# Conv_out loads of half the size in four slots, and a projection one chunk earlier, in a two-layer convolution kernel

**Trace summary.** The page is one execution under the profiler, slowest core; times in us unless marked ns, Lnnn a source line. Parts: engine busy times, 40 slices in busy tenths (PEclk is TensorE's granted clock), DMA queues, the critical chain, the costliest instruction groups (busy, mean ns, idle before and its releaser), DMA issues.

```text
span 4519.9 us, 105047 instructions
## 1 busy us (share of the span) xinstructions
PE 3794.8 (84%) x31008; PEld 2497.6 (55%) x31008; DVE 3274.9 (72%) x5949; ACT 2788.0 (62%) x4521; POOL 1538.9 (34%) x1416
## 2 busy tenths in 40 slices
PE   7799979799797987879979889797897888887962
PEld 4684557545575455754567445673466735566440
DVE  5785679766796767966679567895679955797653
ACT  5677656575575755756657566566656666665730
POOL 1336213371143702446024450335403262132610
PEclk9899999999898999999989999899998999999975
DMA  5369739995499944999459984699847997389949
GB/s 163 114 192 375 252 107 312 327 392 192 124 325 329 384 167 146 328 340 353 162 175 336 352 325 143 208 341 354 294 136 235 334 368 261 119 283 325 380 142 305
DMA packets 736261, 1186.40 MB, mean 262 GB/s; under 512 B 120574, under 2 KB 386223, under 8 KB 735952
## 3 DMA queue, kind: packets, MB, share of 16 engines
q1 hardware_dynamic: 686800, 1144.60, 73.3%
q0 software_dynamic: 49152, 37.87, 3.8%
HBM read 666.27 MB, written 478.15 MB: 253 GB/s over the span
## 4 chain that ended last, share of the span: by engine, by line
PE 29%; issue 26%; POOL 14%; DVE 14%; SPq 7%; DMA 5%; ACT 3%; POOLq 0%; DVEq 0%; ACTq 0%
POOL work L537 13%; PE ps L1322 8%; PE ps L1234 5%; SPq L386 3%; PE ps L1218 3%; DVE work L922 2%; DVE work L773 2%; DMA work<-conv_out 2%; PE ps L1223 2%; PE ps L1241 2%; DMA out<-xr 2%; PE ps L1377 1%; DVE work L927 1%; PE ps L1230 1%; POOL ends L518 1%
## 5 line engine op out<-in xcount | busy, mean ns | idle before, releaser
L1322 PE MATMUL ps<-work,arena 128*128 128x384 f16 x3072 | 1045.2, 340 | 118.7 <-DVE work L927 54.6
L502 POOL DMA_DIRECT2D ends<-arena x384 | 210.2, 550 | 2027.0 <-DVE arena L782 1191.7
L1377 PE MATMUL ps<-work,pwh 128*128 128x512 f16 x3072 | 735.7, 383 | 183.2 <-issue 124.5
L1322 PE MATMUL ps<-work,side 128*128 128x224 f16 x3072 | 805.8, 262 | 2.7 <-ACT side L599 1.3
L1322 PE MATMUL ps<-work,ends 128*128 128x192 f16 x3072 | 763.7, 249 | 0.0
L978 DVE SCALAR_TENSOR_TENSOR yst<-ps,xr 128x512 f32<-128x512 f32 x512 | 329.9, 686 | 547.5 <-PE ps L1377 287.4
L922 DVE TENSOR_TENSOR work<-work,k_mask 128x2304 f16<-128x2304 f16 x512 | 691.8, 1351 | 5.8 <-PE ps L1322 2.0
L1377 PEld LDWEIGHTS ps<-work,pwh 128*128 128x128 f16 x3072 | 284.6, 98 | 607.2 <-issue 305.4
L537 POOL TENSOR_TENSOR work<-arena,work 128x1536 f16<-128x1536 f32 x128 | 425.9, 3329 | 547.1 <-ACT work L648 547.1
L1322 PEld LDWEIGHTS ps<-work,arena 128*128 (+1 forms) x3072 | 442.3, 144 | 254.5 <-issue 229.5
L537 POOL TENSOR_TENSOR work<-work 128x1536 f16<-128x1536 f32 x128 | 433.4, 3386 | 169.4 <-ACT work L648 169.4
(11 more groups left out here) (202 smaller groups left out, 6631.6 us busy)
## 6 DMA issues: line engine op xcount, KB each, us to landing
xr<-in_x SPq DMA_DIRECT2D x512, 512.0 KB, 7.6
block_out<-yst SPq DMA_DIRECT2D x256, 512.0 KB, 6.6
xr<-block_out SPq DMA_DIRECT2D x256, 512.0 KB, 6.0
out<-xr SPq DMA_DIRECT2D x256, 512.0 KB, 5.1
conv_out<-work SPq DMA_DIRECT2D x512, 192.0 KB, 4.8
conv_out<-yst SPq DMA_DIRECT2D x512, 192.0 KB, 4.7
work<-conv_out SPq DMA_DIRECT2D x64, 1536.0 KB, 9.8
arena<-conv_out SPq DMA_DIRECT2D x56, 1536.0 KB, 9.5
```

Of the source, the lines that this page charges most:

```text
L1322: return T.matmul(out, lhs, rhs, start=start, stop=stop, skip_group_check=True)
L1377: mm = T.matmul(ps[2 * g + h][:, :], w[:, q, h * P:(h + 1) * P], parts[d][:, 2 - q if g else q], start=(i == 0 and q == 0), stop=(i == 2 a ...
```

**Timings so far.**

| | before |
|---|---|
| time, median of 3 | 4521.99 us (4521.71 to 4524.83) |
| profiled execution: time, span | 4521.71 us, 4519.9 us |
| PE busy | 3794.8 us (84%) |
| DVE busy | 3274.9 us (72%) |
| ACT busy | 2788.0 us (62%) |
| POOL busy | 1538.9 us (34%) |
| DMA | 1186.40 MB, mean 262 GB/s |

**Task.**

```python
# layer 0
h = einsum('bchw,oc->bohw', x, pw1_w) + pw1_b
mask = top-128 channels by sigmoid(fc2(relu(fc1(mean(h)))))
h = relu(h); offsets = tanh(mean(h) @ off_w.T + off_b)
sel = (h * mask)[:, :128]
for i, ksz in enumerate((3, 5, 7)):            # depthwise, taps scaled and shifted per image
    outs.append(depthwise(sel, base[i] * (1 + scale[i]) + shift[i]))
fused = concatenate(outs, axis=1)              # 3 * 128 channels
x = einsum('bchw,oc->bohw', fused, pw_w[:, :384]) + pw_b + x
# layer 1
x_proj = einsum('bchw,mc->bmhw', x, w_in)      # 16 maps
f = fft2(x_proj); gain from the two strongest directions of |f|
x_enh = ifft2(f * gain).real
return x + einsum('bmhw,cm->bchw', x_enh, w_out)
```

**Modification.** Four things change in phase D. The two slots of conv_out, which held two chunks each, become four that hold one; each has a semaphore of its own, is loaded by a DMA of 768 KB whose contiguous runs in DRAM are 768 bytes instead of 1536, and is freed after its own chunk. The load that is issued ahead of the phase, for 112 of 128 partitions, brings one chunk instead of two. In the slots the data is contiguous per chunk, so the two conversions read without a stride. The projection and what belongs to it come one chunk earlier: TensorE projects the chunk two back, VectorE makes the low part of y right after the block's sum and the collection of the older projection, and ScalarE makes the high part of y ahead of adding the bias to x.

```diff
--- before.py
+++ after.py
@@ -117,7 +117,7 @@
 
         G = ROWS * OUT3
         work3 = sb("work3", [P, 8 * G], F16)
-        gl = [w[:, 0:4 * G].bitcast(F32).rearrange("p (x h f) -> p x h f", x=NTX, h=2) for w in (arena, work3)]
+        gl = [w[:, 2 * G * g:2 * G * (g + 1)].bitcast(F32) for w in (work3, arena) for g in range(2)]
         gh = [work3[:, 4 * G + G * g:4 * G + G * (g + 1)] for g in range(2)]
         glo = [work3[:, 6 * G + G * g:6 * G + G * (g + 1)] for g in range(2)]
         f2 = work3[:, 0:4 * MP].bitcast(F32).rearrange("p (r m u) -> p r m u", r=2, m=M)
@@ -229,7 +229,7 @@
         t_ready = sem("t_ready")
         conv_ready, conv_out = sem("conv_ready"), sem("conv_out")
         g_out = [sem(f"g_out{s}") for s in range(GST)]
-        g_in = [sem(f"g_in{s}") for s in range(2)]
+        g_in = [sem(f"g_in{s}") for s in range(4)]
         g_early = sem("g_early")
         gh_done, glo_done = sem("gh_done"), sem("glo_done")
         yh_done, yl_done = sem("yh_done"), sem("yl_done")
@@ -266,9 +266,6 @@
 
         def hT_tiles(h, ty, w):
             return hT[:, h, 4 * w:4 * w + 4, bass.ds(ty, 1), :, :].rearrange("p x y b c -> p (x y) b c")
-
-        def tiles(ap):
-            return ap.rearrange("p (x f) -> p x f", x=NTX)
 
         def picked(ap, at, *dims):
             return bass.AP(ap.tensor, ap.offset + at, [list(ap.ap[0])] + [list(d) for d in dims])
@@ -408,7 +405,7 @@
                         for s in range(GST):
                             sp.wait_ge(g_out[s], n * GI + 16 * (EARLY // GST + 1))
                             sp.sem_inc(passed["sp"], 1)
-                        sp.dma_start(gl[0][0:EARLY], g_dram[0:EARLY, :, 0, :, :])\
+                        sp.dma_start(gl[0].rearrange("p (x f) -> p x f", x=NTX)[0:EARLY], g_dram[0:EARLY, :, 0, 0, :])\
                             .then_inc(g_early, 16)
                 if mix:
                     mix_group(n, J4 - 1, 3, False, False)
@@ -425,16 +422,15 @@
                 sp.sem_inc(passed["sp"], 1)
 
                 def load_d(j, s):
-                    if s % 2 == 0:
-                        load_g(j, s // 2)
+                    load_g(j, s)
                     load_x(n, 2, j, s)
 
-                def load_g(j, i, free=True):
+                def load_g(j, s, free=True):
                     if free:
-                        sp.wait_ge(glo_done, n * NCH + j * 4 + (2 * i + 2 + C2 - 4))
+                        sp.wait_ge(glo_done, n * NCH + j * 4 + (s + 1 + C2 - 4))
                         sp.sem_inc(passed["sp"], 1)
-                    sp.dma_start(gl[i], g_dram[:, :, bass.ds(j * 2 + i, 1), :, :].rearrange("c x y h f -> c x (y h) f"))\
-                        .then_inc(g_in[i], 16)
+                    sp.dma_start(gl[s].rearrange("p (x f) -> p x f", x=NTX),
+                                 g_dram[:, :, bass.ds(j * 2 + s // 2, 1), s % 2, :].rearrange("c x y f -> c x (y f)")).then_inc(g_in[s], 16)
 
                 def store_y(j, s):
                     sp.wait_ge(x_used, n * XQ + j * 4 + (s + 1 + 2 * NCH + CX))
@@ -442,12 +438,14 @@
                     sp.dma_start(y_dram[:, :, bass.ds((j * 4 + s) * CHUNK, CHUNK)].rearrange("h p x -> p h x"),
                                  yst[s % 2]).then_inc(y_out[s % 2], 16)
 
-                sp.dma_start(gl[0][EARLY:P], g_dram[EARLY:P, :, 0, :, :]).then_inc(g_in[0], 16)
-                for s in range(2):
+                sp.dma_start(gl[0].rearrange("p (x f) -> p x f", x=NTX)[EARLY:P], g_dram[EARLY:P, :, 0, 0, :])\
+                    .then_inc(g_in[0], 16)
+                load_x(n, 2, 0, 0)
+                for s in range(1, 3):
+                    load_g(0, s, False)
                     load_x(n, 2, 0, s)
-                load_g(0, 1, False)
-                for s in range(2, 4):
-                    load_x(n, 2, 0, s)
+                load_g(0, 3, False)
+                load_x(n, 2, 0, 3)
                 store_y(0, 0)
                 for s in range(1, 4):
                     load_d(1, s - 1)
@@ -534,7 +532,7 @@
                 with pool.Fori(0, J4) as j:
                     for s in range(4):
                         pool.wait_ge(gh_done, n * NCH + j * 4 + (s + 1))
-                        PL.tensor_tensor(tiles(glo[s % 2]), gl[s // 2][:, :, s % 2, :], tiles(gh[s % 2]), ALU.subtract).then_inc(glo_done, 1)
+                        PL.tensor_tensor(glo[s % 2], gl[s], gh[s % 2], ALU.subtract).then_inc(glo_done, 1)
 
             with pool.Fori(0, B) as n:
                 phase_c(n)
@@ -643,9 +641,9 @@
             def phase_d(n):
 
                 def convert(j, s):
-                    act.wait_ge(g_in[s // 2], n * (16 * J4) + j * 16 + 16)
+                    act.wait_ge(g_in[s], n * (16 * NCH // 4) + j * 16 + 16)
                     act.wait_ge(pw_ready, n * NCH + j * 4 + (s + 1))
-                    S.copy(tiles(gh[s % 2]), gl[s // 2][:, :, s % 2, :]).then_inc(gh_done, 1)
+                    S.copy(gh[s % 2], gl[s]).then_inc(gh_done, 1)
 
                 def high_block(j, s):
                     act.wait_ge(x_used, n * XQ + j * 4 + (s + 1 + CX + 2 * NCH))
@@ -666,13 +664,13 @@
                     add_bias(0, s)
                 for s in range(2, 4):
                     convert(0, s)
+                    high_block(0, s - 2)
                     add_bias(0, s)
-                    high_block(0, s - 2)
                 with act.Fori(1, J4) as j:
                     for s in range(4):
                         convert(j, s)
+                        high_block(j + (s - 2) // 4, (s - 2) % 4)
                         add_bias(j, s)
-                        high_block(j + (s - 2) // 4, (s - 2) % 4)
                 for s in range(2, 4):
                     high_block(J4 - 1, s)
 
@@ -733,7 +731,6 @@
             dve.sem_inc(lo_done, C2)
             dve.sem_inc(t_ready, CV)
             dve.sem_inc(xp_out, C2)
-            dve.sem_inc(yl_done, C2)
             dve.sem_inc(v_low, 1)
             V.memset(ones[:, :], 1.0).then_inc(setup, 1)
             V.memset(ones16[:, :], 1.0).then_inc(setup, 1)
@@ -972,7 +969,6 @@
                     g = s % 2
                     dve.wait_ge(pw_ready, n * NCH + j * 4 + (s + 1 + C2))
                     dve.wait_ge(xb_done, n * (KH * NCH) + j * 8 + KH * (s + 1))
-                    dve.wait_ge(yl_done, n * NCH + j * 4 + (s + 1))
                     dve.wait_ge(y_out[g], n * YI + j * 32 + 16 * (s // 2 + 1))
                     for h in range(KH):
                         ins = V.scalar_tensor_tensor(out=yst[g][:, h, :], in0=ps[2 * g + h][:, :], scalar=1.0 / (PW1_SCALE * PW_SCALE),
@@ -989,19 +985,19 @@
                                     ps[4 + s % 2][:, 0:ROWS * 2 * M].rearrange("p (y t m) -> p y m t", y=ROWS, t=2),
                                     AX.X, ALU.add).then_inc(xp_out, 1)
 
-                for s in range(4):
+                for s in range(2):
                     block_sum(0, s)
-                    if s > 0:
-                        low_block(0, s - 1)
-                    if s > 2:
-                        project_out(0, s - 3)
+                    low_block(0, s)
+                for s in range(2, 4):
+                    block_sum(0, s)
+                    project_out(0, s - 2)
+                    low_block(0, s)
                 with dve.Fori(1, J4) as j:
                     for s in range(4):
                         block_sum(j, s)
-                        low_block(j + (s - 1) // 4, (s - 1) % 4)
-                        project_out(j + (s - 3) // 4, (s - 3) % 4)
-                low_block(J4 - 1, 3)
-                for s in range(1, 4):
+                        project_out(j + (s - 2) // 4, (s - 2) % 4)
+                        low_block(j, s)
+                for s in range(2, 4):
                     project_out(J4 - 1, s)
 
             done = [0]
@@ -1368,7 +1364,7 @@
                     parts = [a.rearrange("p (t y q x) -> p q y t x", t=NTX, y=ROWS, q=3) for a in (gh[g], glo[g])]
                     for i, (w, d) in enumerate(((pwh, 0), (pwl, 0), (pwh, 1))):
                         if i == 1 and projected:
-                            project(j + (s - 3) // 4, (s - 3) % 4)
+                            project(j + (s - 2) // 4, (s - 2) % 4)
                         if d == 1:
                             pe.wait_ge(glo_done, n * NCH + j * 4 + (s + 1 + C2))
                             pe.sem_inc(passed["pe"], 1)
@@ -1380,7 +1376,7 @@
 
                 def project(j, s):
                     g = s % 2
-                    pe.wait_ge(yl_done, n * NCH + j * 4 + (s + 1 + C2))
+                    pe.wait_ge(yl_done, n * NCH + j * 4 + (s + 1))
                     pe.wait_ge(xp_out, n * NCH + j * 4 + (s + 1))
                     pe.sem_inc(passed["pe"], 1)
                     for part, cols in ((0, 2 * M), (1, M)):
@@ -1394,11 +1390,11 @@
 
                 pe.wait_ge(fc_dve, n * FD + FD)
                 for s in range(4):
-                    pointwise(0, s, s > 2)
```

(3 more changed lines are left out.)

**Effect.** The edit cost 2.6% of the run time.

| | before | after |
|---|---|---|
| time, median | 4522.23 us | 4639.75 us (4632.45 to 4649.88) |
| ratio | | 1.0261, 95% interval 1.0241 to 1.0281 |
| profiled execution: time, span | 4521.71 us, 4519.9 us | 4658.6 us, 4656.8 us |
| PE busy | 3794.8 us | 3818.9 us |
| DVE busy | 3274.9 us | 3518.8 us |

What follows compares the result with a forecast made beforehand. The prediction took full DMA engines in phase D as the bound: 46 us for more packets and 14 us for the early load, against 30 us for smoother loads and 8 us for the tail, about 20 us slower: 4540 us, between 4490 and 4600.

Steps and rivals of the forecast that it cites:

- the phase's tail: End of each phase D: projection one chunk earlier shortens it by perhaps 1 us, 8 us in all.
- The bandwidth argument: Phase D: DMA engines full at 393 GB/s; a chunk's 1.84 MB take 4.67 us, the whole period; PE needs 4.3 us.
- line through two packet sizes: conv_out loads in phase D: 5.7 ns per packet, 512 more packets per chunk, 0.18 us per chunk, 46 us over 256 chunks.
- The early load: Load ahead of phase D brings half as much; 0.69 MB more per image in the full stretch costs 1.7 us, 14 us in all.
- the waits that were named: Phase D, one image: ScalarE's waits on conv_out (34 us) go; VectorE's on the y store (35 us) may shorten.
- smoother loads: conv_out loads in phase D: four slots spread them evenly, each may take some 13 us instead of 9.8; 30 us gained.

**Why the prediction was wrong.**

The forecast was 4540 us, some 20 us slower; 4640 was measured. The direction was right, and the range ended at 4600. What made the kernel slower is the new order: it puts VectorE's low part of y, which cannot run beside GpSimd's subtraction, ahead of the next chunk's sum.

**The step that failed: the new order on VectorE was given no price.** The prediction took the earlier projection as a matter of the phase's tail, 8 us gained, and did not speak of the low part of y, which moved from behind the next chunk's sum to ahead of it. Putting the old order back in the changed kernel, with its slots and short runs kept, gave 4525 us against 4521 before: the order costs 114 us, which is all but 4 of the loss. The 8 us that the earlier projection was to gain don't show: with the projection alone put back, 4640 became 4637 us.

**The main cause, shown.** VectorE's low part of y and GpSimd's low part of conv_out, both subtractions with two inputs in SBUF, don't run at the same time. In the kernel after, 240 of the 256 low parts began inside a GpSimd subtraction, and each ended 1.08 to 1.09 us behind that subtraction's end, after 2.84 us on average; the 16 that began outside one took 1.22 to 1.23 us. In the kernel before, 229 began inside one and ended 1.08 to 1.15 us behind its end, and the other 27 took 1.21 to 1.22 us. Where GpSimd's operation was cut to 192 of its 1536 elements, the low part took 1.23 us instead of the mean of 2.74, and the time fell from 4640 to 4523 us. The Trainium skill, page "SBUF — State Buffer", section "Who interferes with whom", states that a DVE instruction with two SBUF inputs contends with a GpSimd instruction that reads SBUF, and calls such contention an exclusive lock. The trace agrees, with those 1.08 us.

That exclusion was there before the change too. What the change did is to put it on the path: VectorE used to take the next chunk's sum first and had time for a blocked low part, since the next sum was mostly held by something else anyway: in the kernel before, the sums waited 219 us on the y store and 287 us on their products. Now the next sum stands behind the low part, the low part behind the high part and GpSimd, and GpSimd behind a conversion that starts as its load lands. The loop closes through SyncE, which issues a load only behind the y store of a sum. The timeline of the kernel after has it from the sum at 411.32 to the sum at 427.06, three chunks on: sum 1.27 us, store and issue 1.00, load to conversion 7.80, conversion 1.47 and hand-over 0.08, GpSimd 3.11, the low part's rest up to the start of the sum 1.01. That is 15.74 us, or 5.25 per chunk; the mean of all phases, from first to last sum, was 5.35 us per chunk (1326 us) after the change and 4.67 (1157 us) before. With a low part of 1.23 us that starts right behind the high part, at 424.17, the same stretch would be 1.7 us shorter, 4.7 us per chunk; this is an estimate from these rows. The exclusion and its price are shown by the run with GpSimd's operation cut, whose phases took 1204 us, 4.86 per chunk; that this loop is the one which sets 5.25 is read from the trace, and issuing the load ahead of the store was not tried.

**Not the early projection.** TensorE waited 228 us on the low part in the kernel after, which looks like the cause. With projection and collection put back one chunk and all else left, the time was 4637 us, and TensorE's weight loads waited 240 us on the sum in its place. Which of the two other parts of the order matters, the high part ahead of the bias or the low part ahead of the sum, was not separated by a run; the first lets the high part start ahead of two bias operations, 1.33 us together.

**The bandwidth argument held for the kernel before, and was no bound on the loss.** Loads of 768-byte runs in the kernel before, twice as many of half the size, cost 54 us; the prediction's line through two packet sizes had given 46. But from full engines the prediction went on to price a chunk's period by bytes and packets alone. A kernel whose engines are full can still be made to wait on something else: the rate fell from 393 to 352 GB/s.

**The early load had the wrong sign.** The load issued ahead of the phase brings half as much, and the prediction charged 14 us for the 0.69 MB more an image that then fall inside the phase. With the old order put back, the changed kernel took 39 us more from first to last sum of its phases, and only 4 us more in all. So some 35 us came back around them. From the last issued store of conv_out ahead of each phase to the phase's first product, the eight images take 119 us together in the kernel before and 85 with the old order put back, some 4 us less an image. With short runs alone in the kernel before it stays at 115 us, and with runs of 1536 bytes in the kernel after it is 84, so the length of the runs is not the reason. It goes with the loads of one chunk; whether the early load or the slots bring it was not separated.

**The slots gave back part, and not by the waits that were named.** The prediction set 30 us for smoother loads: with four slots ScalarE's waits on conv_out would go, and VectorE's waits on the y store might shrink. Short runs alone, in two-chunk slots, took 4575 us, and 1213 of them from first to last sum of the phases; with four slots, the smaller early load and the order of before, it was 4525 and 1196 us. So 17 of these 50 us came inside the phases. The waits were still there: ScalarE waited 379 us on conv_out in that run and 371 in the kernel before, and VectorE's sum 352 us on the y store and 219. Under the new order one-chunk slots are worth more: with two-chunk slots that order took 4726 us, with four slots and runs as long 4618. In the slower of the two a high part stood behind a conversion that waited 3.26 us for a 1.5 MB load.

**What to carry to other kernels.**

When VectorE and GpSimd both run operations with two SBUF inputs, as in this kernel, look at where one ends against the other before moving either: a duration that includes standing behind the other engine is harmless only as long as something else holds the next operation. In a change that mixes sizes and order, price every reordered operation by what stands right behind it in its engine's order, not by the lag of the result alone. A wait that is large after the change need not be the cause; here it moved to another line at the same size when its reason was taken away.

**What the runs showed of the hardware.**

- The time of VectorE's blocked operation is counted as busy: 2738 ns on average in the kernel after and 1225 ns with GpSimd's operation cut, for the same work. So busy time alone does not show the block; an end that follows the other engine's end by the same 1.08 us each time does. The sum, which reads PSUM and SBUF, kept 676 to 686 ns in all runs.
- GpSimd is held in the same way. In 360:480 us of the kernel before, its 13 subtractions that began inside a low part took 3.42 to 3.69 us and ended 2.96 to 2.98 us behind the low part's end; the other 13 took 3.11 to 3.12 us.
- A DMA share near one does not say that the engines are the bound. With the new order alone in the kernel before, the share was 96.3% at 334 GB/s; the kernel before had 105.5% at 393 GB/s with the same kinds of packets, both over 60 us inside phase D. Per packet that is 0.963 x 960 / 11635 = 79 ns against 1.055 x 960 / 13697 = 74 ns of an engine: the packets themselves grew longer.
- Runs of 768 instead of 1536 bytes for 0.79 of 1.84 MB, in twice as many loads, lowered the rate in the same 60 us from 393 to 372 GB/s.
